# Row parts before the gated product, fields of superblock 4 inside superblock 5, fp32 field products, unread products at the start

## The chip, the core and the metric

The kernel runs on one core of a Trainium2 chip. The engines are TensorE (PE: matrix products; PEld its weight loads), VectorE (DVE), ScalarE (ACT), GpSimd (POOL) and SyncE (SP, which issues most transfers). Each works through its own list in order and waits on semaphores. The metric is device time in microseconds, median of several executions: 399.85 us before.

## What is computed

```
xn  = layernorm(x)                                  # x: 2 x 2048 tokens x 128
s   = xn @ W_spin.T + b_spin
att = softmax((s @ W_J.T) @ s.T / sqrt(128)) @ s    # 2048 x 2048 per batch
A   = tanh(beta * (s + mean(s) @ W_global.T + att))
top 2 of 16 experts per token, weights rw = softmax(two logits)
gu = xn @ Wgu[e] + bgu[e]; gate, up = gu[::2], gu[1::2]
gated = (clip(up, -7, 7) + 1) * min(gate, 7) * sigmoid(1.702 * gate)
out = x + A + sum over 2 experts of rw * (gated @ Wd[e] + bd[e])
```

## The kernel before

Products that must be exact are split: an operand is kept as an fp32r high part and the rest (low part), and `three()` (L455 to L459) sums three fp32r products. ACT writes the high part (`*_hi`), DVE subtracts it to get the low part (`*_lo`).

**Start.** Tokens are loaded in 8 chunks, normalised (`moments`, `inverse` on DVE, `deviation`, `normalise` on ACT), turned by PE (`turn_tokens`) and cut. `queries` makes the query side, `maxima` (L511) unscaled scores of which DVE takes row maxima, `shift_row` and `shift_in` put the maxima into row 0 of the queries, and the score products of a superblock wait for that. `spins_and_logits` gives spins and expert logits.

**Superblocks.** Attention is 8 superblocks k of 512 queries, 16 steps each (i = 16k + j). A step has a score product triple, ACT's exponent and high part, DVE's low part (`prob_lo`), and, two steps behind, a triple with the values (`values`), summed over the superblock in `O`. Beside that DVE takes the maxima of the next superblock; during the first two it also works out the routing. At the end of a superblock `values_hi` (ACT) and `values_lo` (DVE) cut the sum into oTh and oTl, PE's `fields(k, h)` multiplies it with AEh and AEl (the W_J/W_global side with a column that gives the softmax's sum), DVE's `combine` divides and adds, ACT's `squash` is the tanh. PE has one bank E for all small products, handed out in the order of `e_order`.

**Experts.** Five superblocks (80 steps) run, then the experts in 20 groups g of 4 tiles of routed tokens, then three superblocks. In a group PE turns the rows of group g + 1 (L556), multiplies `gate_up` of g (12 products of 256 columns), turns the gated tile of g - 1 (L659, waits for DVE's `gated`), and multiplies `down` of g - 2 (16 products). ACT: `rows_hi` (L826), `gated_hi` (L872), `sigmoid_half` (L878), `y_copy` (L885, waits for `down`); so the high part of the next rows stands behind `y_copy` of this group. POOL multiplies gate and up (L437). DVE: `gated` (L1191), `slot_lo` of the rows (L1115), `gate_up` (L1185, L1186), `slot_lo` of the gated tile. Groups 4 to 17 are a loop of two groups a turn. SP writes results to slots_y.

**Gather.** When all results are written, POOL issues 64 indirect gathers (L448) back to back, beside the last three superblocks; DVE adds and SP stores.

```
act.wait_ge(y_done, g + 1)          # y_copy, ahead of the next rows_hi
pe.wait_ge(ga_ready, g + 1)         # turn_gated: DVE's gated() of that group
```

Of the kernel before, what the change touches and what calls it, by code (L numbers as in the profile page):

```python
# [20 lines left out]
def build(nc, x, W_spin, b_spin, W_global, W_J, beta, Wg, bg, Wgu, bgu, Wd, bd, out):  # L21
# [31 lines left out]
    with ExitStack() as ctx:  # L53
        def sb(name, shape, dt=F32):
            return ctx.enter_context(nc.sbuf_tensor(name, shape, dt))
# [8 lines left out]
        def sem(name):  # L64
            return ctx.enter_context(nc.semaphore(name))
# [21 lines left out]
        oTh, oTl = sb("oTh", [P, 512], F32R), sb("oTl", [P, 512], F32R)  # L87
# [10 lines left out]
        AEh, AEl = sb("AEh", [P, NB, D + 2], F32R), sb("AEl", [P, NB, D], F32R)  # L98
        brow = sb("brow", [1, P])
        grow = sb("grow", [1, NB, P])  # L100
# [21 lines left out]
        bd_hl = [oTh[0:NE, 0:D], oTl[0:NE, 0:D]]  # L122
# [39 lines left out]
        mean_ready, grow_ready = sem("mean_ready"), sem("grow_ready")  # L162
        o_hi, o_lo = sem("o_hi"), sem("o_lo")
# [24 lines left out]
        def field_at(i):  # L188

            k, r = divmod(i - 24, TB)  # L190
            return (k, r // 2) if k >= 0 and r in (0, 2) and k not in (4, 7) else None
# [7 lines left out]
        for i in range(STEPS):  # L199
            if i == MOE_AT:  # L200
                e_order += [("F", 4, 0), ("F", 4, 1)]
            s_order.append(("X", i))
            if i in TURN_AT:
                s_order.append(("T", TURN_AT[i]))
            if query_at(i):
                s_order.append(("G", query_at(i)))
            if i in SPIN_AT:
                e_order.append(("S", *SPIN_AT[i]))
            if i in GLOBAL_AT:
                e_order.append(("M", GLOBAL_AT[i]))  # L210
            if i in COUNT_AT:
                e_order.append(("R", COUNT_AT[i]))
            if field_at(i):
                e_order.append(("F", *field_at(i)))
# [112 lines left out]
        def _(pool):  # L327
# [16 lines left out]
            g.memset(AEh[:, :, D:D + 2].bitcast(F32), 0.0).then_inc(consts, 1)  # L344
            pool.wait_ge(consts, 12)
            g.memset(AEh[0:1, :, D:D + 1].bitcast(F32), 1.0).then_inc(consts, 1)
# [106 lines left out]
        def _(pe):  # L453
# [66 lines left out]

            turn_tokens(0)
# [7 lines left out]
            queries(0)  # L529
            turn_tokens(3)  # L530

# [19 lines left out]
            shift_row(0)  # L551

# [19 lines left out]
            def values(i):  # L572
                k, j = divmod(i, TB)
                b = k // CB
                if j == 0 and k >= 2:
                    pe.wait_ge(o_lo, k - 1)
# [21 lines left out]
            def fields(k, h):  # L598
                o = e_bank("F", k, h)
                b = k // CB  # L600
                pe.wait_ge(o_lo, k + 1)
                pe.wait_ge(grow_ready, b + 1)
                for a in range(2):
                    w, q = D + 2, slice((2 * h + a) * P, (2 * h + a + 1) * P)
                    mm(o[:, a * w:(a + 1) * w], oTh[:, q], AEh[:, b], start=True, stop=False)
                    mm(o[:, a * w:(a + 1) * w], oTl[:, q], AEh[:, b], start=False, stop=False)
                    m = mm(o[:, a * w:a * w + D], oTh[:, q], AEl[:, b], start=False, stop=True)
                m.then_inc(e_fill, 1)
# [85 lines left out]
            fields(4, 0)  # L694
            fields(4, 1)
            pe.wait_ge(e_free, e_no["F", 4, 1] + 1)
# [26 lines left out]
        def _(act):  # L723
# [48 lines left out]
            A(AEh[:, 0, 0:D], O[:, 0, 0:D], ACT.Copy)  # L772
            A(AEh[:, 1, 0:D], O[:, 0, 0:D], ACT.Copy)
# [10 lines left out]
            deviation(7)  # L784
            spins_out(0, 2)
# [8 lines left out]
            normalise(7)  # L794
            A(warm[:], epsc[:], ACT.Exp)
# [20 lines left out]
            def values_hi(k):  # L816
                if k == 0:
                    act.wait_ge(wbd_in, 32)
                act.wait_ge(pv_done, TB * (k + 1))
                A(oTh[:], O[:, k % 2], ACT.Copy).then_inc(o_hi, 1)  # L820
# [13 lines left out]
            def step(i):  # L834
# [14 lines left out]
                if j == 12 and k and k != 5:  # L849
                    squash(k - 1)  # L850
# [12 lines left out]
            shift_in(0)  # L863
            for i in range(MOE_AT):
                step(i)
# [23 lines left out]
            squash(4)  # L889
# [23 lines left out]
        def _(dve):  # L913
# [99 lines left out]
            v.tensor_tensor(RGl[:], O[:, 0, 0:AC], RGh[:].bitcast(F32), ALU.subtract)  # L1013
            for b in range(NB):
                ins = v.tensor_tensor(AEl[:, b], O[:, 0, 0:D], AEh[:, b, 0:D].bitcast(F32), ALU.subtract)
            ins.then_inc(w_cut, 1)
# [115 lines left out]
            ADD_X_AT = {40: 0, 54: 1, 66: 2, 78: 3, 83: 4, 110: 5, 126: 6}  # L1132
# [3 lines left out]
            def step(i):  # L1136
# [14 lines left out]
                if j == 3 and k and k != 5:  # L1151
                    values_lo(k - 1)
# [26 lines left out]
            values_lo(4)  # L1179
# [22 lines left out]
            combine(4, 0)  # L1202
            combine(4, 1)
# [14 lines left out]
            values_lo(7)  # L1218
# [31 lines left out]
```

## Time and profile before

| | before |
|---|---|
| median of 3 runs | 399.85 us (399.06 to 404.18) |
| profiled execution, device time | 400.32 us |
| its span | 398.6 us |
| busy: PE, DVE, ACT, POOL | 350.1, 303.0, 253.8, 215.1 us |
| chain that ended last | PE 46%, DVE 19%, POOL 16%, issue 9% |

The span has five parts, read from the timeline: the start up to the first score product (42.26 us); superblocks 0 and 1, where DVE is the busiest (9.6 to 9.8 of 10 us between 70 and 110 us); superblocks 2 to 4, where PE is busy throughout; the experts, from 205 to 304 us; and the rest, where POOL's gathers run without a pause. A percentage of busy time over the whole span says little here: each part has its own limit.

### The profile page before, as it was taken

What the parts mean: (1) busy time and instruction counts of PE and PEld (TensorE: products, weight loads), DVE (VectorE), ACT (ScalarE), POOL (GpSimd) and SP (SyncE); (2) the same over time, 40 slices, a digit from 0 to 9 for tenths busy, and PEclk for the clock granted to TensorE, in tenths of its full rate; (3) what the DMA queues carried; (4) which work ended last, traced back from release to release, by engine and by line L of the source; (5) the groups of instructions that cost most, each with busy time, mean ns of one, the idle gap of its engine ahead of it and who ended that gap; (6) DMA issues with size and microseconds to landing.
All of it is one profiled execution on the core that took longest, in us unless ns stands there. A gap on an engine that the chain in (4) does not pass through costs nothing.

```text
span 398.6 us, 6386 instructions
## 1 busy us (share of the span) xinstructions
PE 350.1 (88%) x1910; PEld 294.4 (74%) x1912; DVE 303.0 (76%) x602; ACT 253.8 (64%) x517; POOL 215.1 (54%) x245
## 2 busy tenths in 40 slices
PE   2688699887999999999987999999998999999951
PEld 1476488664768788888867989999997887788831
DVE  4887576999989969869865776767765979986653
ACT  4936666564578687687653656656666777678730
POOL 6508794122577788777412344333330777777771
PEclk9999699999999999999998999999999999999985
DMA  5999300000011210212211343334313233325331
GB/s 146 343 298 388 144 0 2 1 0 28 13 48 54 79 46 29 79 54 77 82 54 53 84 128 105 106 105 123 114 54 102 79 79 75 77 75 111 77 78 47
DMA packets 36874, 36.24 MB, mean 91 GB/s; under 512 B 3600, under 2 KB 28656, under 8 KB 36848
## 3 DMA queue, kind: packets, MB, share of 16 engines
q1 hardware_dynamic: 32752, 27.53, 22.3%
q0 software_dynamic: 4096, 8.40, 8.0%
q8 instruction: 12, 0.20, 0.2%
q14 instruction: 14, 0.11, 0.1%
HBM read 19.10 MB, written 16.78 MB: 90 GB/s over the span
## 4 chain that ended last, share of the span: by engine, by line
PE 46%; DVE 19%; POOL 16%; issue 9%; ACT 5%; DMA 2%; SPq 1%; POOLq 0%; DVEq 0%; ACTq 0%
PE PS L457 11%; PE PS L459 11%; PE PS L458 11%; POOL made L448 8%; POOL gy L448 7%; PE PS L511 5%; DVE mx L957 4%; DVE pl L942 3%; PE PS L556 2%; ACT xy L885 2%; PE PS L659 1%; PE PS L667 1%; DVE gu_sb L1185 1%; DVE pl L1115 1%; ACT xn L733 1%
## 5 line engine op out<-in xcount | busy, mean ns | idle before, releaser
L942 DVE TENSOR_TENSOR pl<-PS,ph 128x512 fp32r<-128x512 f32 x128 | 87.8, 686 | 28.6 <-ACT ph L809 27.7
L800 ACT ACTIVATE PS<-PS 128x512 f32<-128x512 f32 x128 | 74.8, 584 | 53.8 <-PE PS L459 52.0
L957 DVE TENSOR_REDUCE mx<-PS 128x1 f32<-128x512 f32 x128 | 84.3, 682 | 12.9 <-PE PS L511 12.9
L809 ACT ACTIVATE ph<-PS 128x512 fp32r<-128x512 f32 x128 | 76.6, 598 | 12.1 <-ACT PS L800 0.4
L418 POOL DMA_INDIRECT slots_x<-xn,posu x64 | 63.2, 988 | 19.8 <-issue 18.9
L437 POOL TENSOR_TENSOR gu_sb<-gu_sb 128x512 f32<-128x512 f32 x20 | 25.5, 1274 | 59.5 <-DVE gu_sb L1186 59.5
L457 PE MATMUL PS<-gq,xT 128*128 128x512 f32 x128 | 52.7, 412 | 5.3 <-ACT gq L814 2.9
L511 PE MATMUL PS<-xT,gq 128*128 128x512 f32 x128 | 50.5, 438 | 6.2 <-DVE mx L957 4.7
L457 PE MATMUL PS<-ph,rows 128*128 128x512 f32 x128 | 51.6, 403 | 4.6 <-DVE pl L942 4.6
L459 PE MATMUL PS<-gq,xT 128*128 128x512 f32 x128 | 50.5, 395 | 0.0
L458 PE MATMUL PS<-gq,xT 128*128 128x512 f32 x128 | 50.5, 394 | 0.0
L459 PE MATMUL PS<-ph,rows 128*128 128x512 f32 x128 | 50.1, 391 | 0.0
L458 PE MATMUL PS<-pl,rows 128*128 128x512 f32 x128 | 50.1, 391 | 0.0
L457 PE MATMUL PS<-wh,ph 128*128 x160 | 46.8, 292 | 0.0
L458 PE MATMUL PS<-wl,ph 128*128 x160 | 45.2, 282 | 0.0
L459 PE MATMUL PS<-wh,pl 128*128 x160 | 45.0, 281 | 0.0
L448 POOL DMA_INDIRECT made<-slots_y,posu x32 | 31.2, 974 | 20.1 <-DMA slots_y<-xy 10.6
L511 PEld LDWEIGHTS PS<-xT,gq 128*128 128x128 f32 x128 | 25.2, 202 | 16.3 <-DVE mx L957 10.8
L448 POOL DMA_INDIRECT gy<-slots_y,posu x32 | 31.1, 972 | 9.7 <-issue 9.7
L1115 DVE TENSOR_TENSOR pl<-PS,ph 128x512 fp32r<-128x512 f32 x40 | 27.5, 686 | 9.3 <-ACT ph L826 8.6
L457 PEld LDWEIGHTS PS<-ph,rows 128*128 128x128 f32 x128 | 24.0, 188 | 11.9 <-DVE pl L942 7.9
L457 PEld LDWEIGHTS PS<-gq,xT 128*128 128x128 f32 x128 | 24.4, 191 | 10.6 <-DVE pl L942 3.4
(183 smaller groups left out, 724.7 us busy)
## 6 DMA issues: line engine op xcount, KB each, us to landing
slots_x<-xs SPq DMA_DIRECT2D x1, 5120.0 KB, 21.5
xy<-slots_x SPq DMA_DIRECT2D x20, 256.0 KB, 2.9
slots_y<-xy SPq DMA_DIRECT2D x20, 256.0 KB, 2.4
xn<-in_L_attn_x SPq DMA_DIRECT2D x8, 256.0 KB, 5.7
w_f<-in_L_ffn_Wgu SPq DMA_DIRECT2D x1, 2048.0 KB, 12.8
late<-in_L_ffn_Wgu SPq DMA_DIRECT2D x1, 2048.0 KB, 18.2
xs<-in_L_attn_x SPq DMA_DIRECT2D x8, 256.0 KB, 3.1
out_y<-made SPq DMA_DIRECT2D x8, 256.0 KB, 2.8
```

The source lines that it names most:

```text
L418: pool.indirect_dma_start(slots_x, bass.IndirectOffsetOnAxis(ap=posu[:, c, t:t + 1], axis=0), xn[:, t], None).then_inc(scat[c], 16)
L437: g.tensor_tensor(gu_sb[:, u, 1], gu_sb[:, u, 1], gu_sb[:, u, 0], ALU.mult).then_inc(au_ready, 1)
L448: pool.indirect_dma_start((made[:, k % 6], gy[:, k % 2])[c][:, t], None, slots_y, bass.IndirectOffsetOnAxis(ap=posu[:, c, 4 * k + t:4 * k ...
L457: mm(o, ah, bh, start=start, stop=False)
L458: mm(o, ah, bl, start=False, stop=False)
L459: return mm(o, al, bh, start=False, stop=stop)
L511: mm(o, gq[:, k % 3, 0, a * P:(a + 1) * P], xT[k // CB][:, 0, 512 * c:512 * c + 512], start=True, stop=True).then_inc(mx_fill, 1)
L800: A(S[:, n % 3], S[:, n % 3], ACT.Exp).then_inc(exp_done, 1)
L809: A(ph[:, i % RING], S[:, n % 3], ACT.Copy).then_inc(s_hi, 1)
L942: v.tensor_tensor(dst, S[:, n % 3], high.bitcast(F32), ALU.subtract).then_inc(s_lo, 1)
L957: v.tensor_reduce(mx4[:, a, c:c + 1], MX[:, n % 2], AX.X, ALU.max).then_inc(mx_free, 1)
L1115: v.tensor_tensor(pair[1], tiles4(T[:, bank]), pair[0].bitcast(F32), ALU.subtract).then_inc(t_lo, 1)
```

## The change

1. **Row parts first.** In DVE's `expert_step` the low part of the rows, `slot_lo(2 * g, ...)`, stands ahead of `gated(g - 1, ...)`.
2. **Fields of superblock 4.** `fields(4, h)` and `combine(4, h)` leave the start of the experts and run in steps 88 and 90, `squash(4)` in step 92, `add_x(4)` in step 94 instead of 83.
3. **fp32 field products.** oT and AE are kept whole; a field is one fp32 product per 128 queries instead of three fp32r ones. DVE's `values_lo` is gone for all superblocks, and so are the cuts of AEl and of the global row. The bias of `down` gets tiles of its own (bd_h, bd_l).
4. **Unread products.** PE makes 4 products of 512 columns after `queries(0)`, 6 after `turn_tokens(3)` and 4 after `shift_row(0)`; nobody reads them. ACT loads the table of the exponent after `deviation(7)`, and `normalise(7)` moves behind `shift_in(0)`.

```diff
@@ tensor
+            def idle_products(n):
+                for _ in range(n):
+                    mm(O[:, 1], Hh[:], xT[0][:, 0, 0:512], start=True, stop=True)
             queries(0)
+            idle_products(4)
             turn_tokens(3)
+            idle_products(6)
...
             shift_row(0)
+            idle_products(4)
...
-                pe.wait_ge(o_lo, k + 1)
-                pe.wait_ge(grow_ready, b + 1)
+                pe.wait_ge(o_kept, k + 1)
+                pe.wait_ge(e_free, e_no["M", b] + 1)
                 for a in range(2):
-                    mm(o[:, a * w:(a + 1) * w], oTh[:, q], AEh[:, b], start=True, stop=False)
-                    mm(o[:, a * w:(a + 1) * w], oTl[:, q], AEh[:, b], start=False, stop=False)
-                    m = mm(o[:, a * w:a * w + D], oTh[:, q], AEl[:, b], start=False, stop=True)
+                    m = mm(o[:, a * w:(a + 1) * w], oT[:, q], AE[:, b], start=True, stop=True)
...
             gate_up(0, columns)
-            fields(4, 0)
-            fields(4, 1)
-            pe.wait_ge(e_free, e_no["F", 4, 1] + 1)
+            pe.wait_ge(e_free, e_no["F", 3, 1] + 1)
             expert_step(1, 1, results=False)
@@ scalar
             deviation(7)
+            A(warm[:], epsc[:], ACT.Exp)
...
-            normalise(7)
-            A(warm[:], epsc[:], ACT.Exp)
...
-                A(oTh[:], O[:, k % 2], ACT.Copy).then_inc(o_hi, 1)
+                A(oT[:], O[:, k % 2], ACT.Copy).then_inc(o_kept, 1)
...
             shift_in(0)
+            normalise(7)
@@ vector
-                v.tensor_tensor(grow[:, b], E[0:1, 0:P], brow[:], ALU.add).then_inc(e_free, 1)
-                dve.wait_ge(e_free, e_no["M", b] + 1)
-                link(v.tensor_copy(AEh[0:1, b, 0:D], grow[:, b]))
-                v.tensor_tensor(AEl[0:1, b], grow[:, b], AEh[0:1, b, 0:D].bitcast(F32), ALU.subtract).then_inc(grow_ready, 1)
-
-            def values_lo(k):
-                dve.wait_ge(o_hi, k + 1)
-                v.tensor_tensor(oTl[:], O[:, k % 2], oTh[:].bitcast(F32), ALU.subtract).then_inc(o_lo, 1)
+                v.tensor_tensor(AE[0:1, b, 0:D], E[0:1, 0:P], brow[:], ALU.add).then_inc(e_free, 1)
...
             def expert_step(g, u, rows=True):
-                gated(g - 1, 1 - u)
                 if rows:
                     slot_lo(2 * g, 0, slotT[1 - u])
+                gated(g - 1, 1 - u)
                 gate_up(g, u)
                 slot_lo(2 * g + (1 if rows else 0), 1 if rows else 0, gatedT[1 - u])
```

DVE's list, first group of the experts' loop, before (L1191 is `gated`, L1115 with TENSOR_TENSOR `slot_lo`, L1185 and L1186 `gate_up`):

```order
L1205 ISA
L1191 SCALAR_TENSOR_TENSOR gu_sb<-th,gu_sb 128x512
L1114 ISA
L1115 TENSOR_TENSOR pl<-PS,ph 128x512
L1182 REGISTER_ALU
L1185 TENSOR_SCALAR gu_sb<-PS 128x512
L1186 TENSOR_SCALAR gu_sb<-PS 128x512
```

The same place in the changed kernel (L1177 is `gated`, L1104 `slot_lo`, L1171 and L1172 `gate_up`):

```order
L1189 ISA
L1104 TENSOR_TENSOR pl<-PS,ph 128x512
L1177 SCALAR_TENSOR_TENSOR gu_sb<-th,gu_sb 128x512
L1168 REGISTER_ALU
L1171 TENSOR_SCALAR gu_sb<-PS 128x512
L1172 TENSOR_SCALAR gu_sb<-PS 128x512
```

`gated` now stands behind the low part of the rows, with everything that follows it.

PE's list at the start, in the changed kernel (L453 to L455 are the triple of `queries(0)`, L493 the turns of chunk 3, L507 the first two maxima):

```order
L453 MATMUL PS<-xT,Hh 128x512
L454 MATMUL PS<-xT,Hh 128x512
L455 MATMUL PS<-xT,Hl 128x512
L520 MATMUL PS<-xT,Hh 128x512 x4
L493 MATMUL PS<-ident,xn 128x128 x4
L520 MATMUL PS<-xT,Hh 128x512 x6
L507 MATMUL PS<-xT,gq 128x512 x2
```

The two L520 rows are the unread products; before, L493 followed the triple and the maxima followed L493.

## Rows read from the trace of the kernel before

**Rows 1.** chain of waits from 296 us: start, us, what (engine, tile, line)

```profile
305.50 2.59 DMA slots_y<-xy
...
308.94 1.03 POOL made L448
...
393.53 0.69 DVE made L1226
```

**Rows 2.** timeline of ACT, last tanh: start, length, line, out<-in, [idle before <-releaser]

```profile
391.29 0.72 ACT L832 ACTIVATE sl<-sl,betac 128x512 f32<-128x512 f32 x1 [5.67 <-DVE sl L990]
```

**Rows 3.** timeline of PE, up to the first score products

```profile
15.47 0.63 PE L458 MATMUL PS<-xT,Hh 128*128 128x512 f32 x1
...
15.90 0.63 PE L459 MATMUL PS<-xT,Hl 128*128 128x512 f32 x1
...
18.82 1.22 PE L511 MATMUL PS<-xT,gq 128*128 128x512 f32 x2 [1.04 <-DVE AEl L1015]
...
42.26 0.76 PE L457 MATMUL PS<-gq,xT 128*128 128x512 f32 x1 [2.95 <-ACT gq L814]
...
49.68 0.66 PE L497 MATMUL PS<-ident,xn 128*128 128x128 f32 x4 [0.70 <-DVE pl L942]
```

**Rows 4.** timeline of ACT ahead of the first score product

```profile
40.15 1.28 ACT L795 ACT_TABLE_LOAD   x1
...
41.55 0.57 ACT L814 ACTIVATE gq<-PS 1x512 fp32r<-1x512 f32 x1
```

**Rows 5.** a stretch: busy PE, PEld, DVE, ACT, POOL; granted clock; DMA share; GB/s

```profile
42.00:44.00 2.00, 1.74 (x5) 1.37 (x6) 0.00 (x0) 0.20 (x2) 0.38 (x2) 0.50 0.49 168
```

**Rows 6.** timeline of DVE in the first two superblocks

```profile
73.99 0.21 DVE L976 CAST AEh<-grow 1x128 fp32r<-1x128 f32 x1
...
74.24 0.28 DVE L977 TENSOR_TENSOR AEl<-grow,AEh 1x128 fp32r<-1x128 f32 x1
...
92.94 0.68 DVE L981 TENSOR_TENSOR oTl<-PS,oTh 128x512 fp32r<-128x512 f32 x1
```

**Rows 7.** timeline of PE: a global product (L591), a field product's six (L605 on)

```profile
72.06 0.38 PE L591 MATMUL PS<-Cg,wglT 128*128 128x128 f32 x2
...
72.52 0.40 PE L458 MATMUL PS<-gq,xT 128*128 128x512 f32 x1
...
72.75 0.40 PE L459 MATMUL PS<-gq,xT 128*128 128x512 f32 x1
...
137.46 0.22 PE L605 MATMUL PS<-AEh,oTh 128*128 128x130 f32 x1
...
138.07 0.44 PE L457 MATMUL PS<-gq,xT 128*128 128x512 f32 x1
```

**Rows 8.** timeline of PE, first product of the second expert group

```profile
211.33 0.88 PE L556 MATMUL PS<-ident,xy 128*128 128x128 f32 x4 [1.40 <-DVE sl L990]
```

**Rows 9.** timelines among the experts: PE, ACT and DVE, in order of time

```profile
218.32 0.66 PE L659 MATMUL PS<-ident,gu_sb 128*128 128x128 f32 x4 [1.08 <-DVE gu_sb L1191]
...
220.75 1.14 ACT L885 ACTIVATE xy<-PS,w_slot 128x128 f32<-128x128 f32 x4 [0.62 <-PE PS L459]
...
244.89 0.60 ACT L826 ACTIVATE ph<-PS 128x512 fp32r<-128x512 f32 x1 [0.33 <-PE PS L556]
...
248.44 1.14 ACT L885 ACTIVATE xy<-PS,w_slot 128x128 f32<-128x128 f32 x4 [0.56 <-PE PS L459]
...
249.02 0.69 DVE L1191 SCALAR_TENSOR_TENSOR gu_sb<-th,gu_sb 128x512 f32<-128x512 f32 x1 [0.86 <-POOL gu_sb L437]
...
249.45 0.61 ACT L826 ACTIVATE ph<-PS 128x512 fp32r<-128x512 f32 x1
...
250.10 0.69 DVE L1115 TENSOR_TENSOR pl<-PS,ph 128x512 fp32r<-128x512 f32 x1 [0.39 <-ACT ph L826]
...
250.23 0.60 PE L659 MATMUL PS<-ident,gu_sb 128*128 128x128 f32 x4
...
291.55 0.60 PE L659 MATMUL PS<-ident,gu_sb 128*128 128x128 f32 x4
```

More of the change, by code:

```diff
@@ L86, in build @@
         xs = sb("xs", [P, 2, 4, D])
-        oTh, oTl = sb("oTh", [P, 512], F32R), sb("oTl", [P, 512], F32R)
+        oT = sb("oT", [P, 512])
+        bd_hl = [sb("bd_h", [NE, D], F32R)[:], sb("bd_l", [NE, D], F32R)[:]]
         nmz = sb("nmz", [P, 4, P])
@@ L97, in build @@
         RGh, RGl = sb("RGh", [P, AC], F32R), sb("RGl", [P, AC], F32R)
-        AEh, AEl = sb("AEh", [P, NB, D + 2], F32R), sb("AEl", [P, NB, D], F32R)
+        AE = sb("AE", [P, NB, D + 2])
         brow = sb("brow", [1, P])
-        grow = sb("grow", [1, NB, P])
         wglT, Cg = sb("wglT", [P, P]), sb("Cg", [P, P])
@@ L121, in build @@
         ohb = xs[:, 1].rearrange("p a d -> p (a d)").bitcast(BF16)[:, 0:NT * NE]
-        bd_hl = [oTh[0:NE, 0:D], oTl[0:NE, 0:D]]
         mean_bc = wglT
@@ L161, in build @@
         e_fill, e_free = sem("e_fill"), sem("e_free")
-        mean_ready, grow_ready = sem("mean_ready"), sem("grow_ready")
-        o_hi, o_lo = sem("o_hi"), sem("o_lo")
+        mean_ready, o_kept = sem("mean_ready"), sem("o_kept")
         tanh_ready = sem("tanh_ready")
@@ L190, in field_at @@
             k, r = divmod(i - 24, TB)
-            return (k, r // 2) if k >= 0 and r in (0, 2) and k not in (4, 7) else None
+            return (k, r // 2) if k >= 0 and r in (0, 2) and k != 7 else None
         def query_at(i):
@@ L199, in build @@
         for i in range(STEPS):
-            if i == MOE_AT:
-                e_order += [("F", 4, 0), ("F", 4, 1)]
             s_order.append(("X", i))
@@ L343, in _ @@
             g.memset(nmz[:], 0.0).then_inc(consts, 1)
-            g.memset(AEh[:, :, D:D + 2].bitcast(F32), 0.0).then_inc(consts, 1)
+            g.memset(AE[:, :, D:D + 2], 0.0).then_inc(consts, 1)
             pool.wait_ge(consts, 12)
-            g.memset(AEh[0:1, :, D:D + 1].bitcast(F32), 1.0).then_inc(consts, 1)
+            g.memset(AE[0:1, :, D:D + 1], 1.0).then_inc(consts, 1)
             g.memset(wbd[:].bitcast(F32), 0.0).then_inc(wbd_clear, 1)
@@ L575, in values @@
                 if j == 0 and k >= 2:
-                    pe.wait_ge(o_lo, k - 1)
+                    pe.wait_ge(o_kept, k - 1)
                 if j == 0 and k in (5, 6):
@@ L771, in _ @@
             A(brow[:], O[0:1, 0, 0:P], ACT.Copy)
-            A(AEh[:, 0, 0:D], O[:, 0, 0:D], ACT.Copy)
-            A(AEh[:, 1, 0:D], O[:, 0, 0:D], ACT.Copy)
+            A(AE[:, 0, 0:D], O[:, 0, 0:D], ACT.Copy)
+            A(AE[:, 1, 0:D], O[:, 0, 0:D], ACT.Copy)
             A(RGh[:], O[:, 0, 0:AC], ACT.Copy).then_inc(w_out, 1)
@@ L848, in step @@
                     values_hi(k - 1)
-                if j == 12 and k and k != 5:
+                if j == 12 and k:
                     squash(k - 1)
@@ L888, in _ @@
             sigmoid_half(0, 0)
-            squash(4)
             for n in range(1, NG):
@@ L1012, in _ @@
             dve.wait_ge(w_out, 2)
[L1013 to L1016, printed above, removed]
+            v.tensor_tensor(RGl[:], O[:, 0, 0:AC], RGh[:].bitcast(F32), ALU.subtract).then_inc(w_cut, 1)
             tokens_lo(2)
@@ L1130, in finish @@
                 v.tensor_tensor(made[:, k % 6], made[:, k % 6], field[:, 4 * k:4 * k + 4], ALU.add).then_inc(fin_ready, 1)
-            ADD_X_AT = {40: 0, 54: 1, 66: 2, 78: 3, 83: 4, 110: 5, 126: 6}
+            ADD_X_AT = {40: 0, 54: 1, 66: 2, 78: 3, 94: 4, 110: 5, 126: 6}
             BOTH_AT = {MOE_AT + 11 + 6 * k: k for k in range(7)}
@@ L1150, in step @@
                         shifts(k + 1)
-                if j == 3 and k and k != 5:
-                    values_lo(k - 1)
                 if field_at(i):
@@ L1178, in _ @@
             slot_lo(1, 1, slotT[1])
-            values_lo(4)
             def gate_up(g, u):
@@ L1201, in _ @@
             gate_up(0, 0)
-            combine(4, 0)
-            combine(4, 1)
             expert_step(1, 1)
@@ L1217, in _ @@
             prob_lo(STEPS - 1)
-            values_lo(7)
             combine(7, 0)
```

## The prediction

> **What bounds the kernel now.** I read the chain of waits first, then each stage's timeline, because the limit is another one in each stage. The chain's last 84.6 us are POOL's: the last store of expert results is issued at 305.50, POOL's gathers start at 308.94 and run back to back, and DVE's last addition starts at 393.53 [rows 1]. Beside them PE and DVE finish the last superblocks; that side arrives with ACT's last tanh at 391.29, 0.72 us long, so 1.5 us ahead of the addition that needs it [rows 2]. So whatever happens after the experts costs nothing while it grows by less than 1.5 us, and gains nothing. The time is decided by when the experts end. Before that, four stages count.
>
> *Start.* PE's first score product is at 42.26, after 2.95 us in which it waited for ACT's row of maxima [rows 3]; ACT had a table load (40.15, 1.28 us) ahead of that row (41.55) [rows 4]. In the stretch behind it the granted clock is 0.50, the level of 1.2 GHz [rows 5]; PE had paused just before. 512-column products then start 0.43 us apart (15.47 and 15.90 [rows 3] are such a pair), later, at 2.4 GHz, 0.23 us (72.52 and 72.75 [rows 7]). *Superblocks 0 and 1:* DVE works without a pause from 70 to 113 us. *Superblocks 2 to 4:* PE does. *Experts:* PE nearly does, at 73.23 us for 16 groups, 218.32 to 291.55, or 4.58 each [rows 9].
>
> **The change, part by part.** The sum is made against the profiled execution, 400.3 us; the median lies 0.5 below.
>
> *Row parts first.* This is the costly one. In the group at 248 us the order of events is [rows 9]: ACT's `y_copy` starts at 248.44, as soon as `down` has ended; DVE's `gated` at 249.02, having waited for POOL only; ACT's high part of the rows at 249.45, behind `y_copy`; DVE's `slot_lo` of the rows at 250.10, having waited 0.39 us for ACT; PE's turn of the gated tile at 250.23, without a wait. `slot_lo` is late because of ACT, not because of `gated`; the gap ahead of it is where `gated` fits. Put ahead, it cannot start sooner, and `gated` moves to its end, 250.7, with PE's turn 0.7 later. PE was ready at 250.23 and now waits until about 251.45. What is worse, this closes a loop: `down` waits for that turn, `y_copy` for `down`, the rows' high part for `y_copy`, `slot_lo` for it, `gated` for `slot_lo`. Once round: `y_copy` to high part 1.01; high part to `slot_lo` 0.65; `slot_lo` to the next DVE operation 0.65 (0.69 long, the next one overlaps a little); `gated` to the turn 0.74 (0.69 and 0.05 of handing over, as between the high part and `slot_lo`); the turn to the next `y_copy` 2.43, as at 218.32 to 220.75, a group in which PE had also waited. Together 5.48 us instead of 4.58. PE and POOL need less (a POOL product ends well before `gated` can start), so the loop sets the pace in the 16 groups from 3 to 18: 16 x 5.48 = 87.7. In six of them PE resumes late because its own loop turns, and the high part waits for PE, as at 244.89 (0.33, and the 0.12 by which it no longer overlaps `y_copy`): 6 x 0.45 = 2.7. That pause can grow when PE comes late to it; I bound it by another 0.4 each. So 90.4 to 92.8 against 73.2, and 0.3 in group 19: +17.5 to +19.9. I take +18.3. Below, nothing is known that could shorten the round but a faster handover, 0.1 each: +16.
>
> *Fields of superblock 4.* PE starts the second group at 211.33, after waits for DVE's combining [rows 8]. Without fields it needs only the low part of the rows, which is there, and the experts' numbers: 0.5 us behind `gate_up(0)`, which ends at 206.8, so 207.3. From there I followed both lists to the turn of group 2's gated tile: group 1's `gate_up` on DVE 210.3, POOL's product to 212.8, `slot_lo` 212.9, `gated` 213.5, PE 214.2 against 218.32 [rows 9], a wait of PE included before as after. -4.1 us, between -3 and -5. This also takes away the low clock that PE ran at after its pauses there. In superblock 5 the same work lies under POOL's gathers: four small products on PE, six small DVE operations. Price there nothing; `add_x(4)`, later by eleven steps, holds SP's `tokens_in(6)` until step 94, still far from its use at 126.
>
> *fp32 fields.* Six fp32r products take 137.46 to 138.07, and 0.05 of the next one, 0.66 us [rows 7]. They are 130 columns wide but start 0.11 apart, where 512 columns take 0.23: each waits for its weights. One fp32 product of 128 columns takes, from 72.06 to 72.52, less the 0.23 of the product between, 0.23 us, in two instructions [rows 7]. Two of them, 0.46: -0.2 per call, and six calls lie in PE's part: -1.2 us. From below: nothing; from above: -2. The Trainium skill, in "TensorE: Matmul & The Clock Gate", section "Back-to-back issue gap", gives N / 2.4 + 2.5 ns between products, 57 ns for 130 columns, and "FP8 and Floating Point Precision" four passes for true fp32: by these, three products would be 0.17 us and an fp32 one 0.23, and the swap would lose 0.7 us in twelve. The row's 0.11 a product contradicts the first rule, and I go by the row.
> On DVE, between 70 and 113 us, two cuts of the global row go, each an operation of 0.21 and one of 0.28 with their handing over, 0.56 together, and one `values_lo` of 0.6 (0.68 less overlap) [rows 6]: -1.7 us, all on the path. Later ones lie beside PE.
>
> *Start.* Ten unread products stand ahead of the first maxima. The first would start at 15.90 + 0.43 = 16.3; four of them end at 18.0, the turns (0.9) at 18.9, six more at 20.2 if PE's clock rises early, 21.5 if not. The maxima started at 18.82 [rows 3], so they come 1.4 to 2.7 late. What PE then does at 2.4 GHz takes half, and DVE, which follows with maxima, cuts and the moments of chunks 6 and 7, loses 0.2 to 1.5; I take 0.9, and 0.15 for the table load, now ahead of spins that PE needs. Against that, ACT's row of maxima can start 2.2 us sooner (1.63 of normalising, 1.28 and 0.2 of table load and its use are no longer ahead; it becomes ready at 39.3). So the first score product comes at about 40.9, and PE has paused less than before, with four unread products in the pause, so I expect it at 2.4 GHz. Following the lists: the exponent of step 0 at 42.3 (behind `normalise(7)`), two maxima and the low part on DVE to 44.4, the next turns, step 1's low part to 45.9, and the turns of chunk 6 at 45.9 against 49.68 [rows 3]. -3.8 us. If the clock is at 1.2 GHz here all the same, only the 1.3 of the earlier row is left; if the start costs nothing and PE stays fast through the maxima, -6.
>
> **Sum.** 400.3 - 3.8 - 1.7 - 1.2 - 4.1 + 18.3 = 407.8; by the median 407.4.
>
> **Rivals.** *Faster, since the order costs nothing.* `gated` had 0.5 us to spare: it ended at 249.7, PE took its tile at 250.23. If `slot_lo` delays `gated` by less than that in each group, the experts keep their pace and the other parts give 400.3 - 10.8 = 389.5, by the median 389. That needs the rows' high part 1.2 us sooner, that is ahead of `y_copy`. For it: the two groups before the first `y_copy` are like that. Against it: ACT's list has `y_copy` first in all the others. *PE falls to 1.2 GHz among the experts.* PE would stand still for 1.1 us in each group. At 211.33 it had fallen after two pauses of 1.4 us with six small products between them. Between two of the new pauses stand 36 products, which speaks against it. A group's 12 products of `gate_up` took 1.4 us more at the low clock, `down` and the turns 2: if it happened in four groups, +14, 421 us. *The start doesn't gain.* Unread products cost 2.7 and the clock is low at the scores anyway: -3.8 becomes about 0, 411.5. *The reordering costs more*, the pause of PE's loop being longer behind a stalled turn: up to 410.
>
> **Numbers.** The main case, the loop at 5.3 to 5.6 us with the other gains near what I give: 0.75, 403.5 to 411.5. The order costs nothing or little: 0.09, 388 to 396. Clock falls among the experts: 0.07. The start gives nothing or costs: 0.09, 410 to 413. The range of 8 in 10 is 402 to 413. 2% is 8 us, about what a measurement here can tell from no change, so the line is 407.85, and my main case straddles it: slower 0.46, within 2% 0.46, faster 0.08.
>
> **What would show it.** Right: in the changed profile L1177 waits for L1104, not for POOL; PE's turn L661 waits for L1177 in every group from 3 to 18, about 1 us; turns of the gated tile are 5.5 us apart, 5.9 where PE's loop turns; L1104 of the rows waits longer for ACT than 0.39. The second group's first product comes 0.5 us behind `gate_up(0)`. A field call takes 0.46 us on PE. The first score product is near 41 with the clock at 1.00 behind it. POOL's gathers still run without a pause, and start 3.4 us behind the last store. Wrong: turns 4.6 apart; or a clock of 0.50 between 200 and 300 us; or POOL waiting for DVE's additions, which would mean that the end has another limit.

## The result, and the profile after

| | before | after |
|---|---|---|
| median | 399.82 us (10 runs, 398.0 to 404.18) | 415.05 us (10 runs, 412.84 to 416.29) |
| profiled execution | 400.3 us | 412.9 us |
| its span | 398.6 us | 411.2 us |

The changed kernel is slower, by a ratio of 1.0383 (95% interval 1.0355 to 1.0411). The forecast was 407.4 (402 to 413), so the loss is 7.7 us larger than forecast. The profiled execution is near the lowest of the changed kernel: it has a mean granted clock of 0.971, and those at 415.8 us and more have 0.954 to 0.962. All readings of the trace below are against its 412.9. Against the 407.8 of the sum it misses by 5.1 us, and those the trace can show; the 2.2 from there to the median lie in executions of which there is no trace.

Busy time on the page of the changed kernel, first line of its first part:

```profile
PE 346.8 (84%) x1892; PEld 288.6 (70%) x1894; DVE 297.3 (72%) x588; ACT 254.0 (62%) x517; POOL 211.5 (51%) x245
```

PE, DVE and POOL do a little less work than before and ACT the same (254.0 against 253.8), and the span is 12.6 us longer: something waits. The waits of the changed kernel (engine, tile, line, whom it waited for: us in total, times, longest):

```profile
POOL gu_sb L433 <- DVE gu_sb L1172: 83.7, 20, 5.4
...
DVE pl L1104 <- ACT ph L825: 43.2, 18, 3.2
...
PE PS L661 <- DVE gu_sb L1177: 12.4, 17, 1.7
...
PE PS L560 <- POOL xy L423: 13.2, 13, 1.2
```

Before, POOL waited 59.5 us for DVE here, DVE 8.6 us for ACT's high part of the rows, PE in one group only (1.08 us, [rows 9]) for the gated tile. Two of the four lines were forecast (L1104 and L661). The fourth, pauses of PE ahead of the turns of the rows (L560), is where my sum was short: before there were nine such pauses among the experts, 5.7 us in all (seven put down to DVE's low part, two to "issue"), now there are 16, 14.8 us in all (13 put down to POOL, three to "issue"). Here is one group where PE's loop turns (the longest of them, 6.60 us) and the beginning of the next one, and last the two rows of ACT of a usual group where it turns, rows of the timeline in order of time:

```profile
251.55 1.14 ACT L885 ACTIVATE xy<-PS,w_slot 128x128 f32<-128x128 f32 x4 [0.56 <-PE PS L455]
252.71 0.65 PE L560 MATMUL PS<-ident,xy 128*128 128x128 f32 x4 [1.19 <-POOL xy L423]
...
253.75 0.60 ACT L825 ACTIVATE ph<-PS 128x512 fp32r<-128x512 f32 x1 [1.05 <-PE PS L560]
...
254.38 0.69 DVE L1104 TENSOR_TENSOR pl<-PS,ph 128x512 fp32r<-128x512 f32 x1 [3.18 <-ACT ph L825]
...
254.98 0.68 DVE L1177 SCALAR_TENSOR_TENSOR gu_sb<-th,gu_sb 128x512 f32<-128x512 f32 x1
...
255.72 0.66 PE L661 MATMUL PS<-ident,gu_sb 128*128 128x128 f32 x4 [0.93 <-DVE gu_sb L1177]
...
258.15 1.14 ACT L885 ACTIVATE xy<-PS,w_slot 128x128 f32<-128x128 f32 x4 [0.56 <-PE PS L455]
258.92 0.65 PE L560 MATMUL PS<-ident,xy 128*128 128x128 f32 x4 [0.81 <-POOL xy L423]
...
259.67 0.60 ACT L825 ACTIVATE ph<-PS 128x512 fp32r<-128x512 f32 x1 [0.38 <-PE PS L560]
...
264.07 1.14 ACT L885 ACTIVATE xy<-PS,w_slot 128x128 f32<-128x128 f32 x4 [0.56 <-PE PS L455]
265.98 0.60 ACT L825 ACTIVATE ph<-PS 128x512 fp32r<-128x512 f32 x1 [0.77 <-PE PS L560]
```

The loop of the prediction is there, member by member: `y_copy` 251.55, high part 253.75, `slot_lo` 254.38, `gated` 254.98, turn 255.72, next `y_copy` 258.15. From high part to next `y_copy` it takes 4.40 us (forecast 0.65 + 0.65 + 0.74 + 2.43 = 4.47). But `y_copy` to high part is 2.20 us here (1.91 to 1.96 in the five other groups where the loop turns) and 1.52 in the next group, not 1.01: ACT waits for PE's turns of the rows, which start 1.19 and 0.81 us after PE has ended `down`. The turns of the gated tile, group by group, give the account (the first row is group 2, the last two are groups 18 and 19):

```profile
206.76 0.66 PE L661 MATMUL PS<-ident,gu_sb 128*128 128x128 f32 x4 [0.65 <-DVE gu_sb L1177]
...
304.01 0.66 PE L661 MATMUL PS<-ident,gu_sb 128*128 128x128 f32 x4 [0.65 <-DVE gu_sb L1177]
...
308.46 0.60 PE L661 MATMUL PS<-ident,gu_sb 128*128 128x128 f32 x4
```

| part of the profiled execution | before | after | difference | forecast |
|---|---|---|---|---|
| up to the turn of group 2's gated tile | 218.32 | 206.76 | -11.6 | -10.8 |
| groups 3 to 18 | 73.23 (4.58 each) | 97.25 (6.08 each) | +24.0 | +18 |
| group 19 | 3.90 | 4.45 | +0.55 | +0.3 |
| from there to the end, with what lies around the span | 104.8 | 104.4 | -0.4 | 0 |

So the gains came a little larger than forecast, and the miss of this execution is in the length of a group: 6.08 us against 5.65 to 5.80 (90.4 to 92.8 over 16).

The start, timeline of PE in the changed kernel, beside [rows 3] (L520 are the unread products, L493 turns of tokens; the last row is chunk 6's):

```profile
16.05 1.10 PE L520 MATMUL PS<-xT,Hh 128*128 128x512 f32 x4
16.98 0.60 PE L493 MATMUL PS<-ident,xn 128*128 128x128 f32 x4
17.34 1.64 PE L520 MATMUL PS<-xT,Hh 128*128 128x512 f32 x6
18.81 0.62 PE L507 MATMUL PS<-xT,gq 128*128 128x512 f32 x2
...
39.34 0.47 PE L453 MATMUL PS<-gq,xT 128*128 128x512 f32 x1
...
45.18 0.66 PE L493 MATMUL PS<-ident,xn 128*128 128x128 f32 x4 [0.70 <-DVE pl L941]
```

The maxima start at 18.81, as before at 18.82. The products already run at 2.4 GHz (10 products and the turns fit into 16.05 to 18.81; 0.43 apart at the low level they alone were 4.3). That the ten unread products look free here has two reasons that are not theirs. The fp32 fields took a cut from DVE's list ahead of the maxima (L1015 of [rows 3]). And the products were close together before the first unread one (the triple starts at 14.96, 15.55 and 15.81). From the first product of `queries(0)` to the maxima it is 3.85 us here and 3.68 to 4.86 in the nine traces that have unread products and the shorter cut, 3.54 and 3.55 in the three that have the shorter cut alone: they cost 0.1 to 1.3 us, 0.7 in the mean. Chunk 6's turns stand at 45.18 instead of 49.68, 4.5 us gained, 3.8 forecast. Stretches of both kernels behind the first score product (busy PE, PEld, DVE, ACT, POOL; granted clock; DMA share; GB/s), before:

```profile
41.00:44.00 3.00, 1.74 (x5) 1.37 (x6) 0.40 (x2) 1.19 (x4) 1.15 (x5) 0.50 0.67 243
44.00:48.00 4.00, 3.73 (x14) 2.71 (x13) 2.49 (x4) 2.74 (x6) 3.29 (x2) 0.53 0.19 66
```

and after:

```profile
41.00:44.00 3.00, 1.95 (x11) 1.41 (x10) 2.62 (x5) 2.87 (x7) 0.49 (x3) 1.00 0.29 102
44.00:48.00 4.00, 3.30 (x21) 2.52 (x20) 3.61 (x6) 2.58 (x7) 3.91 (x2) 1.00 0.18 66
```

The end: the last store, POOL's first gather behind it, as in [rows 1], chain of waits of the changed kernel:

```profile
318.51 2.67 DMA slots_y<-xy
322.03 1.03 POOL made L444
```

3.5 us between them (3.4 before), and 89.2 us from the first gather to the end (89.7 before). What happens behind the experts didn't matter, as said.

### The profile page after: what moved, and what is told of

Its sections match the earlier page's. It is cut to its first block, busy times and chain, and to the rows that moved or that the text cites. A ratio compares the mean times of both kernels' runs of the same rounds, so it can differ in the third digit from the quotient of the medians.

```text
span 411.2 us, 6328 instructions
## 1 busy us (share of the span) xinstructions
PE 346.8 (84%) x1892; PEld 288.6 (70%) x1894; DVE 297.3 (72%) x588; ACT 254.0 (62%) x517; POOL 211.5 (51%) x245
## 4 chain that ended last, share of the span: by engine, by line
PE 36%; DVE 21%; POOL 20%; issue 12%; ACT 6%; DMA 2%; SPq 1%; POOLq 0%; DVEq 0%; ACTq 0%
PE PS L453 9%; PE PS L454 9%; PE PS L455 9%; POOL made L444 7%; POOL gy L444 7%; DVE mx L956 5%; POOL gu_sb L433 4%; PE PS L507 4%; DVE pl L941 3%; PE PS L560 3%; ACT ph L825 2%; DVE gu_sb L1171 2%; DVE gu_sb L1172 2%; DVE gu_sb L1177 2%; ACT xn L733 1%
## 5 line engine op out<-in xcount | busy, mean ns | idle before, releaser
L808 ACT ACTIVATE ph<-PS 128x512 fp32r<-128x512 f32 x128 | 76.5, 598 | 11.8 <-ACT PS L799 0.4
L1104 DVE TENSOR_TENSOR pl<-PS,ph 128x512 fp32r<-128x512 f32 x40 | 27.6, 691 | 48.0 <-ACT ph L825 43.2
L453 PE MATMUL PS<-gq,xT 128*128 128x512 f32 x128 | 52.6, 411 | 2.1 <-DVE pl L941 2.1
L453 PE MATMUL PS<-ph,rows 128*128 128x512 f32 x128 | 51.6, 403 | 3.2 <-DVE pl L941 3.1
L507 PE MATMUL PS<-xT,gq 128*128 128x512 f32 x128 | 48.4, 418 | 6.9 <-DVE mx L956 6.7
L455 PE MATMUL PS<-ph,rows 128*128 128x512 f32 x128 | 50.1, 392 | 0.0
L455 PE MATMUL PS<-gq,xT 128*128 128x512 f32 x128 | 50.1, 392 | 0.0
L453 PE MATMUL PS<-wh,ph 128*128 x160 | 46.7, 292 | 0.5 <-issue 0.5
L455 PE MATMUL PS<-wh,pl 128*128 x160 | 45.0, 282 | 0.0
L872 ACT ACTIVATE ph<-PS 128x512 fp32r<-128x512 f32 x20 | 11.9, 597 | 41.4 <-PE PS L661 41.4
L507 PEld LDWEIGHTS PS<-xT,gq 128*128 128x128 f32 x128 | 24.3, 192 | 16.7 <-DVE mx L956 12.7
L453 PEld LDWEIGHTS PS<-wh,ph 128*128 128x128 f32 x160 | 31.2, 195 | 1.1 <-issue 1.0
```

The lines of the kernel that those rows point to most:

```text
L453: mm(o, ah, bh, start=start, stop=False)
L455: return mm(o, al, bh, start=False, stop=stop)
L507: mm(o, gq[:, k % 3, 0, a * P:(a + 1) * P], xT[k // CB][:, 0, 512 * c:512 * c + 512], start=True, stop=True).then_inc(mx_fill, 1)
L808: A(ph[:, i % RING], S[:, n % 3], ACT.Copy).then_inc(s_hi, 1)
L1104: v.tensor_tensor(pair[1], tiles4(T[:, bank]), pair[0].bitcast(F32), ALU.subtract).then_inc(t_lo, 1)
```

## The experiments

Theory A: rows first costs the whole loss, by the loop through DVE, ACT and PE, and its round is longer than I said because PE's sequencer reads the expert numbers and turns its loop between the turn of the gated tile and the turns of the rows. While PE waits for the gated tile the sequencer stands at that wait too, so it has no lead to hide this in. Rival B: PE waits for POOL's memset of the row tile, as the trace names it. Rival C: the loss has a second source (clock, fields, the start).

**Each half alone.** The changed kernel with this edit:

```diff
             def expert_step(g, u, rows=True):
+                gated(g - 1, 1 - u)
                 if rows:
                     slot_lo(2 * g, 0, slotT[1 - u])
-                gated(g - 1, 1 - u)
```

> The changed kernel with only the order of VectorE's list among the experts put back (gated product ahead of the rows' low part). If that order is the whole loss, the turns of the gated tile go back from 6.08 us apart to 4.58, 24 us over 16 groups and 0.5 in the last one, and what is left are the gains of the other parts: 399.8 - 11.6 = 388, between 386.5 and 390, TensorE no longer waiting for the gated product. Rival, that the other parts cost something behind the experts or clash with them: 392 or more.

Measured: 389.97 us, ratio 0.9743 (0.9716 to 0.9770). And the kernel before with the opposite edit, alone:

> The kernel before with only the rows' low part put ahead of the gated product. If that edit alone makes the loss: 399.8 + 24.5 = 424, turns of the gated tile 6.1 us apart. If the round is as long as I had added it up in the prediction (5.48, six of 5.9): 417.5. If the loss comes from the other parts: 400.

Measured: 423.71 us, ratio 1.0600 (1.0582 to 1.0618). The swap of two operations costs 24.2 us on the kernel before (399.48 beside it), and 25.1 on the changed one (415.05 - 389.97). The other parts gain 9.5. Rival C falls: the order is the whole loss.

**PE's loads of expert numbers ahead of the wait**, within one turn of the loop (numbers of an odd group are read in the even one, ahead of its wait for the gated tile):

```diff
+                ahead = loads(then) if then is not None else None
                 turn_gated(g - 1, 1 - u, 1 if rows else 0)
...
-                expert_step(2 * j, 0)
-                expert_step(2 * j + 1, 1)
+                r = expert_step(2 * j, 0, then=2 * j + 1)
+                expert_step(2 * j + 1, 1, have=r)
```

> The changed kernel, TensorE's loads of expert numbers for the next group issued ahead of its wait for the gated product, wherever both groups stand in one turn of its loop (the loop's second groups, and the groups outside it). Theory: TensorE's pause of 0.8 us ahead of the rows' turns is its own sequencer, which reads the expert numbers behind the wait; then the pause goes in these groups, ScalarE's high part no longer waits 0.38 for TensorE, and each is 0.5 shorter: 415 - 4.5 = 410.5. Rival, that GpSimd's ones in the token rows come late, as the profile's wait says: pause and time unchanged, 415. The pause of 1.2 us where the loop turns stays with both.

Measured: 409.92 us, ratio 1.0286 (1.0240 to 1.0331). Timeline of PE, a group whose loads stay behind the wait and the next, whose loads stand ahead of it:

```profile
251.39 0.65 PE L560 MATMUL PS<-ident,xy 128*128 128x128 f32 x4 [1.21 <-POOL xy L423]
...
254.41 0.66 PE L661 MATMUL PS<-ident,gu_sb 128*128 128x128 f32 x4 [0.93 <-DVE gu_sb L1183]
...
256.64 0.62 PE L560 MATMUL PS<-ident,xy 128*128 128x128 f32 x4
...
259.85 0.66 PE L661 MATMUL PS<-ident,gu_sb 128*128 128x128 f32 x4 [1.15 <-DVE gu_sb L1183]
```

The pause is gone exactly where the loads were moved (256.64), and still 1.21 us where they weren't. Rival B falls: in this trace POOL's memsets, one a group, start at 238.62, 244.94 and 250.49, and the turns of the rows, which need one more each, at 244.58 and 251.39. The turn at 244.58 ran ahead of the memset at 244.94, so the one at 251.39 needed no later one than that, and it had ended 6.3 us before. The name in the bracket is that of the last event before PE went on, not of its cause.

**PE's loop written out as well**, so that the loads can stand early in every group:

```diff
-            with pe.Fori(2, NG // 2 - 1) as j:
...
+            for g in range(2, NG - 1):
+                r = expert_step(g, g % 2, have=r, then=g + 1)
```

> As the run before, and TensorE's loop over the expert groups written out, so that no group has the loads behind the wait or a turn of the loop. Theory (sequencer): no pauses, every round 5.45 us as added up in the prediction without them, 16 x 5.45 = 87 instead of 97: 405. Rival (GpSimd's ones late): 415, the pause of 0.8 still there in every group. If only the turn of the loop costs: 6.6 goes to 5.9, 410.

Measured: 402.06 us, ratio 1.0063 (1.0046 to 1.0080), 3 us below what I expected. PE waits in no group ahead of the rows. What is left is the bare loop:

```profile
249.69 0.66 PE L661 MATMUL PS<-ident,gu_sb 128*128 128x128 f32 x4 [1.16 <-DVE gu_sb L1179]
...
252.13 1.14 ACT L887 ACTIVATE xy<-PS,w_slot 128x128 f32<-128x128 f32 x4 [0.57 <-PE PS L455]
253.14 0.62 ACT L827 ACTIVATE ph<-PS 128x512 fp32r<-128x512 f32 x1
...
255.14 0.66 PE L661 MATMUL PS<-ident,gu_sb 128*128 128x128 f32 x4 [1.16 <-DVE gu_sb L1179]
```

`y_copy` to high part 1.01, and 5.45 from turn to turn: this is the 5.48 of the prediction. The loop was sized right for a PE that has no pauses of its own.

**The loop written out, the loads left where they were:**

> The changed kernel, rows first as it is, with PE's expert loop written out group by group, the loads of the expert numbers where they were, behind the wait for the gated product. Tells the loop's turn from the loads. Theory: the loads behind the wait cost 0.8 us of pause in every group, the turn of the loop another 0.4 in the even ones: so the pauses become 0.8 in all groups, and turns 5.9 apart; 415.0 - 7 x 0.4 = 412. Rival: the turn of the loop is all of it, also in odd groups in some way: pauses gone everywhere, 403, as with the loads early.

Measured: 405.01 us, ratio 1.0119 (1.0092 to 1.0147), below what I expected. Timeline of this kernel, the two rows ahead of the rows' high part in one group:

```profile
254.72 1.14 ACT L881 ACTIVATE xy<-PS,w_slot 128x128 f32<-128x128 f32 x4 [0.56 <-PE PS L455]
255.13 0.63 PE L560 MATMUL PS<-ident,xy 128*128 128x128 f32 x4 [0.45 <-POOL xy L423]
255.86 0.60 ACT L821 ACTIVATE ph<-PS 128x512 fp32r<-128x512 f32 x1
```

The pause is 0.45 us, not 0.8, and most of it lies under `y_copy`, which ends at 255.86. So the loads alone are 0.34 to 0.53 us; in the loop they are 0.81 (their addresses then hang on the loop's register, and so do the counts that PE waits for; the two were not tried apart), and 1.2 where the loop turns. Since `y_copy` covers the first 0.4 us, it is mostly the loop's share that hurts: 10.0 of the 13.0 us between 415.05 and 402.06 go with the loop written out, 3.0 with the loads. Of these 3.0 (3.5 between the two traces) 1.0 is there at chunk 6's turns already (45.74 against 44.79), where both kernels are alike, so the loads may be worth nearer 2.

**ACT's `y_copy` behind the rows' high part**, on top of the run at 402.06:

```diff
                     rows_hi(2 * n, 0, n + 1, 1 - u)
+                if n >= 3:
+                    y_copy(n - 3, 1 - u)
                 gated_hi(2 * n + more, more, n - 1, 1 - u)
                 sigmoid_half(n, u)
-                if n >= 2:
-                    y_copy(n - 2, u)
+            y_copy(NG - 3, 1)
```

> The changed kernel with rows first, PE's loop written out and its loads early (402.06, turns of the gated tile 5.45 apart), and ACT's y_copy behind the rows' high part instead of ahead of it. This tests the loop by its members: down, y_copy, high part, slot_lo, gated, turn. If y_copy is a member as I reckoned (1.0 us from its start to the high part), the high part comes 0.4 us sooner (it then waits for PE's turns of the rows, 0.65 us behind down), and the groups shrink by 0.3 to 0.5: turns 5.0 to 5.1 apart, 395 to 397 us. By my prediction's rival that the order costs nothing with the high part 1.2 us sooner: 388 or less. If y_copy isn't in the loop: 402.

Measured: 393.88 us, ratio 0.9866 (0.9841 to 0.9892). Timeline of the round:

```profile
250.94 0.66 PE L661 MATMUL PS<-ident,gu_sb 128*128 128x128 f32 x4 [0.65 <-DVE gu_sb L1180]
...
253.17 0.63 PE L560 MATMUL PS<-ident,xy 128*128 128x128 f32 x4
253.89 0.60 ACT L827 ACTIVATE ph<-PS 128x512 fp32r<-128x512 f32 x1 [1.08 <-PE PS L560]
254.39 1.14 ACT L887 ACTIVATE xy<-PS,w_slot 128x128 f32<-128x128 f32 x4
...
255.87 0.66 PE L661 MATMUL PS<-ident,gu_sb 128*128 128x128 f32 x4 [0.65 <-DVE gu_sb L1180]
```

4.93 us a round, 0.51 less. `y_copy` was a member of the loop, and its place is now taken by the turns of the rows. The loop is still closed: with the high part 0.5 us sooner, the order still costs (4.93 us a group against 4.11 with the gated product first).

**Gated first, PE's loop written out, with the loads early and without:**

> The changed kernel with three edits in the expert loop: the gated product again ahead of the row parts on VectorE, PE's loop written out group by group, and PE's loads of the next group's expert numbers placed ahead of its wait for the gated product. With the gated product first PE waits for the row parts only where its own loop turns (six groups, 0.45 us each as before the change, and 0.33 plus the overlap in each). My theory (PE's sequencer reads expert numbers between the turn of the gated tile and the row turns): six to seven pauses go, 2.7 to 5 us less than the 389.97 of the run with the gated product first: 385 to 387. Rival (with the gated product first PE is the limit through its products alone, and the sequencer has a lead except at the loop's turn, or VectorE closes the loop at once): 389 to 390, no change.

Measured: 381.35 us, ratio 0.9537 (0.9517 to 0.9557): the fastest version of the study, 18.35 us below the kernel before (399.70 beside it), and 4 us better than my theory had it. The run behind it tells why.

> The changed kernel with the gated product first and PE's loop written out, the expert numbers loaded where they were, behind the wait for the gated product. Beside 389.97 (loop) and 381.35 (loop written out, loads early): PE has a lead there, it waits for no gated tile. Theory: with a lead the loads are hidden, and the loop's turn is what costs: 381 to 382.5. Rival: the loads cost a pause even so: 385 to 388.

Measured: 385.23 us, ratio 0.9647 (0.9622 to 0.9671). Theory and rival each hold in part: of the 8.6 us gained, 4.7 are the loop's (389.97 to 385.23), but the loads cost 3.9 even where PE waits for no tile. Timelines of PE in the fastest version and then with the loads late:

```profile
252.16 0.60 PE L661 MATMUL PS<-ident,gu_sb 128*128 128x128 f32 x4
...
254.34 0.62 PE L560 MATMUL PS<-ident,xy 128*128 128x128 f32 x4
```

```profile
250.55 0.60 PE L661 MATMUL PS<-ident,gu_sb 128*128 128x128 f32 x4
...
253.03 0.63 PE L560 MATMUL PS<-ident,xy 128*128 128x128 f32 x4
```

From the gated turn over `down` to the rows' turn it is 2.18 us in one and 2.48 in the other, with the same four turns and sixteen products in both and a granted clock of 1.00. With the loop as it was (389.97), PE stood still there for up to 1.0 us, 6.2 us in ten groups, as here:

```profile
252.68 0.65 PE L560 MATMUL PS<-ident,xy 128*128 128x128 f32 x4 [0.97 <-DVE pl L1104]
```

The stages of the expert loop side by side, each from its own trace (turns of the gated tile from group 2 to group 18, divided by 16):

| DVE's order | PE's loop | loads | `y_copy` | us per group | median |
|---|---|---|---|---|---|
| rows first | loop | late | ahead | 6.08 | 415.05 |
| rows first | written out | late | ahead | 5.54 | 405.01 |
| rows first | written out | early | ahead | 5.46 | 402.06 |
| rows first | written out | early | behind | 4.93 | 393.88 |
| gated first | loop | late | ahead | 4.58 | 389.97 |
| gated first | written out | late | ahead | 4.31 | 385.23 |
| gated first | written out | early | ahead | 4.11 | 381.35 |

**The other parts, priced one by one** on the changed kernel with the gated product first (389.97). The fields of superblock 4 back at the experts' start (`fields(4, 0)`, `fields(4, 1)` behind `gate_up(0)`, `combine`, `squash` and `add_x` where they were):

> The changed kernel with the gated product first, and the fields of the fifth superblock back at the experts' start (PE's products, VectorE's combining, ACT's tanh there, and the addition of the tokens at step 83). Beside the run with the gated product first alone (389.97). Theory of my prediction: the move is worth 4.1 us: 394.1, PE's second group starts again behind waits for the combining. Rival: the move is worth little since the fields lie on PE and VectorE in any case: 390 to 391.

Measured: 392.69 us, ratio 0.9819 (0.9798 to 0.9839). The move is worth 2.7 us, not 4.1. PE's second group starts behind a wait again, the row that answers to [rows 8], with a granted clock of 0.53 from 203 to 206 us:

```profile
203.18 1.08 PE L562 MATMUL PS<-ident,xy 128*128 128x128 f32 x4 [1.40 <-DVE sl L987]
```

The start as before (no unread products; table load and `normalise(7)` ahead of the row of maxima):

> The changed kernel with the gated product first, and the start as before: no unread products, the table load and the normalising of the last chunk ahead of the first row of maxima on ACT. Beside 389.97. Theory: the start is worth 3.8 to 4.5 us: 394 to 394.5, the clock at 1.2 GHz behind the first scores, and chunk 6's turns near 49.2. Rival: the gain seen at chunk 6's turns is absorbed before the experts by VectorE, which sets the pace from 70 to 113 us: 390 to 391.

Measured: 393.43 us, ratio 0.9862 (0.9810 to 0.9913). The start is worth 3.5 us; chunk 6's turns are at 49.69 again. Only the unread products left out:

> The changed kernel with the gated product first and without its fourteen unread products; the other part of the start (table load and the last chunk's normalising later on ACT) stays. Tells the clock from ACT's order within the 3.5 us that the start gave. Theory of the prediction: unread products cost PE about 0.9 us at the maxima and keep it at 2.4 GHz behind the first scores; without them the row of maxima is still sooner, but the clock is at 1.2 GHz there: only 1.3 of the gain is left, 392.2. Rival 1 (ACT's order is all): 389.5 to 390. Rival 2 (the clock is all): 393.4, as with the whole start undone.

Measured: 389.81 us, ratio 0.9769 (0.9747 to 0.9790), not to be told from 389.97. Its stretches behind the first score product:

```profile
38.00:41.00 3.00, 2.23 (x9) 1.63 (x9) 2.17 (x3) 2.22 (x6) 2.31 (x5) 0.68 1.01 387
41.00:44.00 3.00, 2.30 (x9) 1.62 (x7) 1.81 (x4) 2.30 (x6) 0.45 (x1) 0.75 0.14 50
```

The clock is lower without them, as the theory had it (1.00 with them), but chunk 6's turns come at 46.41, not far from the kernels that have them (44.79 to 46.34 in nine traces). Reckoned from the first product of `queries(0)`, since the starts differ among executions, it is 31.67 us against 30.22 to 31.22. By the ratios they are worth 1.0 us, with intervals that overlap, by the medians nothing; this stays open. ACT's order has most or all of the start's gain, so rival 1 stands nearer than the theory. Last, the fp32 fields alone (the other three parts undone):

> The kernel before with only the fp32 fields (no parts of the values and of the global row, one fp32 product for three fp32r ones), the gated product first, start and place of the fifth superblock's fields as before. The prediction's price: 1.7 us on VectorE in the first two superblocks and 1.2 on PE, 2.9 in all: about 396.6. If the three other parts add up (389.97 with all, 392.69 without the move, 393.43 without the start), 396.2. Rival (an fp32 product in two instructions is slower than three fp32r ones, by the rule of the Trainium skill that I weighed, and VectorE's operations were not on the path): 399 to 400, no gain.

Measured: 395.74 us against 399.04 beside it, ratio 0.9913 (0.9889 to 0.9937), 3.3 us. The three parts add up: 3.3 + 3.5 + 2.7 = 9.5, which is what the run with all of them gains. That it fits to a tenth is luck: by the intervals each is good to 1 or 2 us.

## Why the prediction was wrong

**The direction and the place were right.** The loop was read off the trace of before, with its members, and `slot_lo` was rightly said to be late because of ACT. The run without PE's pauses has a round of 5.45 us against 5.48 forecast, and taking `y_copy` out of the loop shortened it by 0.51.

**The step that failed** is "PE and POOL need less", with "That pause can grow when PE comes late to it; I bound it by another 0.4 each". The term for PE's pauses was 2.7 us, up to 5.1 with the bound. The trace without pauses has 5.46 us a group, the changed kernel 6.08: the term is 16 x 0.62 = 9.9 us. Two things went wrong in it, and the turns of the gated tile tell them apart. I counted pauses only where the loop turns; the ten other groups of the sixteen, which I gave none, hold 4.2 us of the 9.9. Seven of them are the loop's odd groups. They have the same loads, hidden before by PE's lead, and that lead is what a stalled turn takes away: 0.81 us of pause in most of them, 0.5 of it on the loop (1.52 against 1.01). The six groups where the loop turns hold the other 5.7: there `y_copy` to high part became 1.91 to 2.20 instead of 1.46, which is 0.45 to 0.74 more where my bound was 0.4. I had noticed that a pause might grow, and took 0.4 for it from no row; before, PE's pauses ahead of the rows' turns were up to 0.8 us long, and I had priced only the 0.45 of them that reached ACT.

**The other terms.** *Fields of superblock 4:* -4.1 forecast, -2.7 measured; the wait and the low clock are gone as said. The two traces compared differ by 1.4 us at chunk 6's turns already (46.34 with the move, 44.96 without), where the kernels are alike, so the 1.4 that are missing may be no more than that; this stays open. *fp32 fields:* -2.9 forecast (-1.7 on DVE, -1.2 on PE), -3.3 measured. A call on PE lasts from 131.07 to the score product behind it:

```profile
131.07 0.61 PE L609 MATMUL PS<-AE,oT 128*128 128x130 f32 x4
131.43 0.47 PE L453 MATMUL PS<-gq,xT 128*128 128x512 f32 x1
131.75 0.39 PE L454 MATMUL PS<-gq,xT 128*128 128x512 f32 x1
```

The two score rows start 0.32 apart where 0.23 is the rule, so 0.45 in all against 0.66 [rows 7], as forecast at 0.46. The row was the better guide than the formula that I took from the Trainium skill's "TensorE: Matmul & The Clock Gate", section "Back-to-back issue gap", by which the swap would have lost time: no run here agrees with 57 ns for these products. I had misapplied it, since the section gives the formula for isolated products, and about 81 ns for each of a stream of 128 columns with weight loads between; the 110 ns here are above that too. *Start:* -3.8 forecast, -3.5 measured by undoing it (-4.5 by chunk 6's turns in the trace), though for another reason: I gave the unread products the clock, which was worth little; the sooner row of maxima carries it. The 0.9 us that I charged for them ahead of the maxima is near the 0.7 of the traces in the mean; in the profiled execution it was 0.3, and hidden.

**The rivals.** Order costs nothing (389): the number is that of the run with the gated product first, but the mechanism didn't occur; even with the high part ahead of `y_copy` the order costs (it comes 0.5 us sooner then, and the rival asked for 1.2). Clock falls among the experts (421): it did fall once in the profiled execution,

```profile
240.00:245.00 5.00, 4.73 (x28) 4.74 (x29) 2.58 (x5) 1.46 (x4) 0.17 (x1) 0.66 0.37 105
```

and cost little there (turns 236.67 to 243.22, 6.55 us, against 6.3 to 6.6 in other groups where the loop turns), since the slower products eat PE's own waits. The executions with a lower mean clock are longer (415.81 to 416.51 us at 0.954 to 0.962), so a part of the median's 2.2 us above the traced one may be this; no trace shows it. The start doesn't gain (411.5): it gained 3.5. Reordering costs more (410): this was the right rival, the pause, but with its price cut short.

## What to carry to other kernels

When a change makes an engine wait in a loop, list what its sequencer does between that wait and its next instruction (reads of indices into registers, address work, the loop's own turn). While the engine has a lead a part of this is hidden in it (with a lead the loads still cost 3.9 us here, and the loop 4.7); behind a wait it is exposed each time, so a cyclic path must be summed with it. And before an operation is put ahead of another in a list, ask which of the two closes a loop over the other engines: here 0.69 us of DVE work moved by one place cost 24 us in 20 groups, while moving PE's reads of expert numbers ahead of the wait and writing its loop out gave 8.6 us in the good order and 13 in the bad one.

## What the runs showed of the hardware

- Reading twelve expert numbers into PE's registers behind a wait delayed the next product by 0.34 to 0.53 us in straight code, 0.81 within a loop and up to 1.2 where the loop turned. With a lead of PE 0.3 us of it was still seen in some groups (2.48 against 2.18).
- The trace puts such a pause down to whatever semaphore event came last (POOL's memset, DVE's low part), or to "issue"; neither was the cause.
- Stretches at 1.2 GHz among the experts cost next to nothing while PE had waits in its loop: in the run at 402.06, the two groups with such stretches took 5.67 and 5.67 us instead of 5.44, and the next ones 5.40 and 5.38. In untraced executions it may be otherwise: at 409.92 three executions had a mean granted clock of 0.977 and took 409.5 to 410.0 us, one had 0.951 and took 413.34.
- The granted clock alone doesn't tell the speed early on. In this stretch of the kernel before it reads 1.00, and yet products of 144 columns start 0.21 apart (20.39 and 20.60), twice the 0.11 of 34.26 and 34.37; the pair of 512 columns in [rows 3], 0.43 apart as at 1.2 GHz, lies in the stretch ahead of it, which reads 1.00 too:

```profile
20.00:26.00 6.00, 5.49 (x23) 4.76 (x21) 5.31 (x19) 2.65 (x7) 0.00 (x0) 1.00 1.05 335
```

In the changed kernel products of 512 columns start 0.23 apart from 16.05 on (four from 16.05 to 16.98), under the same reading. The unread products are not the reason: the two ahead of them are 0.26 and 0.24 apart already, and in the run at 389.97 the same four take from 16.56 to 18.16, 0.40 apart, again under 1.00. Both the spacing of like products and the clock have to be read. Why the two differ there was not tried.
